# Quantised self-attention: masked query copies shared by four heads, and the softmax factor taken in the rounding instruction

### Which function is being tuned?

```python
def _fq(x, delta, zp, n_bits):
    xi = _round_ste(x / delta) + zp
    xq = jnp.clip(xi, 0.0, 2.0 ** n_bits - 1.0)
    return (xq - zp) * delta

def _attn(x, ctx, wq, wk, wv, wo, bo, dq, dk, dv, dw):
    ...                                   # b=2, n=m=1024, H=16, DH=16
    sim = jnp.einsum('bhid,bhjd->bhij', _fq(q, dq, 128.0, 8), _fq(k, dk, 128.0, 8)) * SCALE
    attn = jax.nn.softmax(sim, axis=-1)
    out = jnp.einsum('bhij,bhjd->bhid', _fq(attn, dw, 0.0, 8), _fq(v, dv, 128.0, 8))
    out = out.transpose(0, 2, 1, 3).reshape(b, n, D)
    return out @ wo + bo

h1 = _ln(x, ln1_g, ln1_b)
x = _attn(h1, h1, a1_wq, a1_wk, a1_wv, a1_wo, a1_bo, d_q1, d_k1, d_v1, d_w1) + x
```

### What was edited?

The masked copies of a half of the heads are four instead of eight: copy e holds the rows of head e and those of head e+4, and the matmul takes 64 of the 128 rows, of which only one head's 16 are not zero. Two sets of copies alternate between tiles. GpSimd makes four instructions of two copies for each tile, after the roundings of heads 5, 7, 9 and 11. The product of the reciprocal and one over the step is no longer computed on VectorE; GpSimd's rounding takes both as its two scalars.

```diff
+        quarter16 = sb("quarter16", [P, HH // 2], BF16)
...
-        QM = et_all[:, 0:S].bitcast(BF16).rearrange("p (h q) -> p h q", h=H)
+        QM = et_all[:, 0:S].bitcast(BF16).rearrange("p (s f e q) -> p s f e q", s=2, f=DC, e=HH // 2)
...
-            def sa_mask(t, pair):
-
-                h, half = 2 * pair, 2 * pair // HH
-                g.tensor_tensor(QM[:, h:h + 2, :], QT1[:, half, t * P:(t + 1) * P].unsqueeze(1).broadcast_to((P, 2, P)),
-                                head_of16[:, h % HH:h % HH + 2].unsqueeze(2).broadcast_to((P, 2, P)), ALU.mult).then_inc(signal("sa_qm"), 1)
+            def sa_mask(t, half, e):
+
+                g.tensor_tensor(QM[:, t % 2, half, e:e + 2], QT1[:, half, t * P:(t + 1) * P].unsqueeze(1).broadcast_to((P, 2, P)),
+                                quarter16[:, e:e + 2].unsqueeze(2).broadcast_to((P, 2, P)), ALU.mult).then_inc(signal("sa_qm"), 1)
...
             def sa_round(k):
-                pool.wait_ge(signal("sa_fac"), k + 1)
+                pool.wait_ge(signal("sa_rec"), k + 1)
                 if k >= SAN:
                     pool.wait_ge(*landed(k - SAN))
-                g.tensor_scalar(RB[k % SAN], EX[:, k % SAB, :], rfac[:, k % SAB:k % SAB + 1], 1.0, ALU.mult, ALU.mult).then_inc(signal("sa_rn"), 1)
+                g.tensor_scalar(RB[k % SAN], EX[:, k % SAB, :], rrec[:, k % SAB:k % SAB + 1], inv[:, 3:4], ALU.mult, ALU.mult).then_inc(signal("sa_rn"), 1)
...
-            for pair in range(H // 2):
-                sa_mask(0, pair)
+            for n in range(4):
+                sa_mask(0, n // 2, n % 2 * 2)
...
-                if h % 2 and t < T - 1:
-                    sa_mask(t + 1, h // 2)
+                if h in (5, 7, 9, 11) and t < T - 1:
+                    sa_mask(t + 1, (h - 5) // 4, (h - 5) % 4)
...
-                if h % 2 == 0:
-                    pe.wait_ge(signal("sa_qm"), k // 2 + 1)
+                half, rows_ = h // HH, slice(h % HH // 4 * 64, (h % HH // 4 + 1) * 64)
+                if h % HH == 0:
+                    pe.wait_ge(signal("sa_qm"), 4 * t + 2 * half + 2)
                 for c in range(2):
                     at = t // TB * S + c * 512
-                    mm = pe.matmul(sa_bank[k % SAS][:, c, :], QM[:, h, :], KT1[:, h // HH, at:at + 512], start=True, stop=True)
+                    mm = pe.matmul(sa_bank[k % SAS][:, c, :], QM[rows_, t % 2, half, h % 4, :], KT1[rows_, half, at:at + 512], start=True, stop=True)
...
+            link(v.tensor_reduce(mx[:, 0, 0:4], head_of[:].rearrange("p (i e) -> p e i", e=4), AX, ALU.add))
+            link(v.tensor_copy(quarter16[:], mx[:, 0, 0:4]))
...
-            def sa_factor(k):
-                dve.wait_ge(signal("sa_rec"), k + 1)
-                v.tensor_scalar(rfac[:, k % SAB:k % SAB + 1], rrec[:, k % SAB:k % SAB + 1], inv[:, 3:4], None, ALU.mult).then_inc(signal("sa_fac"), 1)
...
-                if 0 <= k - REC_LAG < SAH:
-                    sa_factor(k - REC_LAG)
```

More of the change, by code:

```diff
@@ L200, in program @@
         rrec = sb("rrec", [P, SAB])
-        rfac = sb("rfac", [P, SAB])
         SP = ps("SP", [P, NG, 512])
```

### What did one profiled run look like?

One profiled execution on the slowest core, in us unless ns is written; L12 is line 12 of the kernel. 1 busy time (PEld: TensorE's weight loads), 2 busy tenths in 40 slices (PEclk: granted clock), 3 DMA queues, 4 the chain that ended last, 5 costly groups with the idle time before them and its releaser, 6 DMA issues.

```text
span 1276.2 us, 19550 instructions
## 1 busy us (share of the span) xinstructions
PE 1006.7 (79%) x6991; PEld 583.4 (46%) x6991; DVE 873.3 (68%) x1465; ACT 703.1 (55%) x1384; POOL 600.5 (47%) x566
## 2 busy tenths in 40 slices
PE   4888878888899998777777777777745665799998
PEld 3656655565566665222232223322223443465565
DVE  2777999999722134788889999899846898412211
ACT  2456666565422224788888888888843454211110
POOL 2254353544500000688898889898842555200000
PEclk7789999999999999666667666667566777899999
DMA  7710001010000010397887887878850000000000
GB/s 200 186 12 1 1 22 51 18 50 1 1 1 1 0 67 1 85 163 160 160 166 160 162 161 166 159 159 172 153 97 1 1 1 1 1 17 1 16 16 17
DMA packets 308299, 89.49 MB, mean 70 GB/s; under 512 B 292396, under 2 KB 306670, under 8 KB 307950
## 3 DMA queue, kind: packets, MB, share of 16 engines
q1 hardware_dynamic: 308205, 88.28, 32.8%
HBM read 16.31 MB, written 4.83 MB: 17 GB/s over the span
## 4 chain that ended last, share of the span: by engine, by line
PE 35%; DVE 21%; POOL 17%; issue 15%; DMA 6%; POOLq 3%; ACT 3%; SPq 1%; DVEq 0%; ACTq 0%
POOL E L519 11%; PE MP L765 9%; PE SP L885 9%; DVE nmx L1435 6%; PE SP L786 4%; DVE mx L1218 4%; DVE sm L1235 3%; POOLq L444 3%; PE SP L814 2%; DMA AT<-E 2%; POOL ET L509 2%; DVE X L1257 2%; PE MP L700 2%; DMA QTr<-E 1%; DVE X L1262 1%
## 5 line engine op out<-in xcount | busy, mean ns | idle before, releaser
L519 POOL TENSOR_SCALAR E<-hT,rfac 128x1024 uint8<-128x1024 f32 x256 | 287.3, 1124 | 52.8 <-DVE rfac L1443 46.5
L1435 DVE TENSOR_REDUCE nmx<-SP 128x1 f32<-128x1024 f32 x171 | 207.7, 1215 | 14.9 <-PE SP L836 14.2
L1095 ACT ACTIVATE hT<-SP,nms 128x1024 f32<-128x1024 f32 x171 | 190.6, 1115 | 5.6
L836 PE MATMUL SP<-kq,ET 128*128 128x512 bf16 x342 | 149.8, 534 | 16.7 <-ACT hT L1095 12.9
L1001 ACT ACTIVATE ET<-TP 128x512 f32<-128x512 f32 (+3 forms) x192 | 95.4, 525 | 98.1 <-PE TP L667 97.5
L442 POOL TENSOR_TENSOR E<-E,rec 128x1232 f32<-128x1232 f32 x32 | 72.7, 2273 | 118.5 <-DVE rec L1240 85.4
L1218 DVE TENSOR_REDUCE mx<-SP 128x16 f32<-128x1232 f32 x64 | 91.4, 1428 | 41.5 <-PE SP L648 32.3
L442 POOL TENSOR_TENSOR hT<-hT,rec 128x1232 f32<-128x1232 f32 x32 | 73.2, 2287 | 90.1 <-DVE rec L1240 64.5
L885 PE MATMUL SP<-XT,big 128*128 128x512 f32 x256 | 110.6, 593 | 1.5 <-ACT XT L955 1.5
L1435 DVE TENSOR_REDUCE nmx<-TP 128x1 f32<-128x1024 f32 x85 | 103.3, 1215 | 8.5 <-PE TP L836 8.5
L509 POOL TENSOR_TENSOR ET<-kq,head_of 128x256 bf16<-128x256 bf16 x128 | 78.2, 614 | 48.3 <-DVE V L1428 48.3
(11 more groups left out here) (223 smaller groups left out, 2069.8 us busy)
## 6 DMA issues: line engine op xcount, KB each, us to landing
X<-in_x SPq DMA_DIRECT2D x4, 512.0 KB, 6.8
big<-in_L_xattn_W SPq DMA_DIRECT2D x2, 1024.0 KB, 9.8
scratch<-AT SPq DMA_DIRECT2D x4, 512.0 KB, 2.7
A<-scratch SPq DMA_DIRECT2D x2, 1024.0 KB, 5.4
big<-in_L_xattn_ff_w SPq DMA_DIRECT2D x1, 2048.0 KB, 7.5
out<-X SPq DMA_DIRECT2D x4, 512.0 KB, 2.9
w_L_xattn_ff_w<-in_L_xattn_ff_w SPq DMA_DIRECT2D x1, 1024.0 KB, 7.5
AT<-E SPq DMA_TRANSPOSE x64, 2.8
```

The source lines that it names most:

```text
L519: g.tensor_scalar(RB[k % SAN], EX[:, k % SAB, :], rfac[:, k % SAB:k % SAB + 1], 1.0, ALU.mult, ALU.mult).then_inc(signal("sa_rn"), 1)
L836: mm = pe.matmul(sa_bank[k % SAS][:, c, :], QM[:, h, :], KT1[:, h // HH, at:at + 512], start=True, stop=True)
L1095: s.activation(EX[:, i, :], sa_bank[k % SAS].rearrange("p a n -> p (a n)"), ACT.Exp, bias=nms[:, i:i + 1], scale=sim_reg, accum_out=rsum[: ...
L1435: v.tensor_reduce(nmx[:, k % SAB:k % SAB + 1], sa_bank[k % SAS].rearrange("p a n -> p (a n)"), AX, ALU.max, negate=True).then_inc(signal(" ...
```

### How fast was the old version?

| | before |
|---|---|
| time, median of 3 runs | 1276.46 us (1274.03 to 1280.0) |
| the profiled execution, own time | 1277.9 us |
| the profiled execution, span | 1276.2 us |
| busy share of the span | PE 79%, PEld 46%, DVE 68%, ACT 55%, POOL 47% |
| self-attention, first to last maximum (L1435) | 519.4 to 935.2 us |
| maximum, L1435, DVE, 128x1 from 128x1024 f32 | x256, mean 1215 ns |
| scores, L836, PE, 128x512 bf16 | x512, means 534 and 557 ns |
| product of two tensors, L442, POOL, 128x1232 f32 | mean 2273 ns |
| granted TensorE clock from 519 to 948 us | 0.63 to 0.64 |
| DMA share from 519 to 948 us | 79.4% |

### What was expected?

The prediction saw no single bound on the self-attention, with ScalarE's pace untouched and its 43 us of idle time as the ceiling. Two fifths of that gave 1276.5 - 17 = 1259 us, range 1243 to 1274 us.

### Did it help?

Slower: a run takes 1.1% more time than it did.

The changed kernel took 1289.99 us (median of 4 runs, 1288.09 to 1294.01), the kernel before beside it 1275.24 us. The ratio is 1.0113, with a 95% interval of 1.0076 to 1.0151: slower by 1.1%, where a gain of 1.4% was forecast. The profiled execution took 1290.97 us, its span is 1289.3 us.

A forecast was written before the change was run, and what follows sets the result against it.

The forecast's parts named there:

- I expect no gain from the 64 rows: Self-attention score matmuls: halving the rows gains nothing, as each matmul still streams 512 columns.
- expected transposes to start earlier: Self-attention: about 0.2 us less from exponential to rounding, up to 0.6 us behind a mask, so TensorE's queue stalls less.
- ACT's pace, which the change does not touch: Self-attention: ScalarE starts unstalled steps 1.45 us apart, so its 256 steps alone need 371 us.
- The sum, 17 us: Self-attention: two fifths of ScalarE's 43 us idle time would be gained; late transpose landings keep the remainder.
- The way named to the slow side: GpSimd's two-scalar rounding might take 1.89 us, the kernel about 1370 us; chance 0.06 for slower by over 0.5%.

The follow-up runs named there:

- e2: Kernel before with only the factor moved from VectorE into GpSimd's two-scalar rounding: 1270.12 us, ratio 0.9968.
- e3: Kernel before with only the score matmuls taken over 64 rows: 1289.93 us, ratio 1.0097.
- e5: Changed kernel with the new small buffer placed last: 1277.47 us, ratio 1.0002 to the kernel before.
- e7: Changed kernel with scores over all 128 rows and the small buffer placed last: 1266.04 us, ratio 0.9922 to the kernel before.
- e1: Changed kernel with score matmuls over all 128 rows again: 1277.59 us, ratio 1.0018 to the kernel before.
- e4: Changed kernel with the rounding's second scalar a constant, 255.0: 1285.23 us, ratio 1.0076 to the kernel before.
- e6: Kernel before with 32 unused bytes a partition ahead of the transpose buffers: 1285.73 us, ratio 1.0087.

### Why was the prediction wrong?

The prediction named the stage, the work that leaves VectorE and GpSimd, and the size of what leaves. It went wrong because one side effect of the diff was judged free and another was not seen at all; each cost about as much as the rest of the change gains.

**The main cause: two side effects, each worth 11 to 14 us.** The parts of the change that were meant to save work do save it: with the score matmuls put back to 128 rows and the new small buffer placed behind the others, the kernel takes 1266.04 us, 0.9922 of before (0.9906 to 0.9939). The scores over 64 rows, which hold TensorE's granted clock at 0.50, cost 0.97% when made alone in the kernel before (1289.93 us). The small buffer ahead of `E` and the transpose targets was tried in the kernel before as 32 unused bytes in its place: each transpose then takes 1.49 us of the DMA engines instead of 1.32, at a cost of 0.87% (1285.73 us). Summed, -0.78 + 0.97 + 0.87 = 1.06%, and 1.13% was measured. Taken out of the changed kernel one at a time they give 1277.59 us (the rows) and 1277.47 us (the buffer) for its 1289.99. In the profiled executions the self-attention, from first to last maximum, took 415.9 us before and 424.3 changed, 424.8 with the rows alone, 421.4 with the unused bytes alone, and 402.9 in the changed kernel without the two.

**"I expect no gain from the 64 rows: each matmul streams the same 512 columns."** This is the first step that failed. The columns are the same, but the clock is not. With 64-row scores alone the granted clock was 0.50 from 545 to 935 us, 5 tenths in each slice of the self-attention; with 128 rows 0.65, since it rose now and then. One such rise in the kernel before, to 1.00 from 748.5 to 753.5 us, came behind the matmuls that end a tile (745.14 to 747.20 us) and the scores that TensorE then caught up on. Windows of the kernel before around it, then of the changed kernel around the end of another tile:

```profile
core 0: us, PE busy (x) PEld busy (x) DVE busy (x) ACT busy (x) POOL busy (x), PEclk, DMA share, GB/s
739.00:746.00 7.00, 5.66 (x44) 2.58 (x43) 6.50 (x14) 6.44 (x16) 7.00 (x8) 0.50 0.79 152
747.00:753.00 6.00, 3.82 (x43) 1.97 (x41) 5.23 (x13) 3.52 (x10) 3.63 (x5) 0.88 0.58 130
754.00:761.00 7.00, 5.10 (x43) 1.49 (x42) 6.78 (x16) 6.66 (x15) 6.50 (x8) 0.59 0.91 183
```

```profile
695.00:702.00 7.00, 7.00 (x46) 2.87 (x44) 5.15 (x8) 5.37 (x14) 5.59 (x7) 0.50 0.81 155
702.00:709.00 7.00, 6.50 (x43) 1.81 (x42) 6.00 (x12) 5.16 (x12) 5.65 (x6) 0.50 0.74 141
```

TensorE is busy for all of 695 to 702 us in the changed kernel, and the clock still does not rise. What it costs is seen in the timelines of TensorE, where it catches up: in the kernel before, first a score pair at the low clock and then steps at the high one, and in the changed kernel steps at the low clock:

```profile
738.46 1.03 PE L836 MATMUL SP<-kq,ET 128*128 128x512 bf16 x2 [0.23 <-ACT hT L1095]
...
748.10 0.73 PE L836 MATMUL SP<-kq,ET 128*128 128x512 bf16 x2
748.67 0.35 PE L845 MATMUL MP<-V,ET 128*128 128x16 f16 x8
748.87 0.59 PE L836 MATMUL SP<-kq,ET 128*128 128x512 bf16 x2
```

```profile
703.56 1.03 PE L836 MATMUL SP<-kq,ET 64*128 64x512 bf16 x2
704.52 0.38 PE L845 MATMUL MP<-V,ET 128*128 128x16 f16 x8
704.84 1.03 PE L836 MATMUL TP<-kq,ET 64*128 64x512 bf16 x2
```

At the low clock two score matmuls take 1.03 us, over all 128 rows (738.46) and over 64 (703.56): the fewer rows do not make a matmul longer, they keep the clock low (0.50 for 0.65). Scores and values of a step follow each other in 0.77 us before (748.10 to 748.87) and in 1.28 us after (703.56 to 704.84). In the changed kernel ScalarE can take a step in 1.32 us, so at 1.28 us a delay of TensorE is hardly ever made up; in the kernel before VectorE takes 1.45 us (both are read further down). This last link is read from the traces and not shown by a run: no run holds the clock low with all rows in use.

How busy TensorE is by its records does not tell by itself whether the clock rises. With 64-row scores alone it was busy for 342 of 390 us and stayed at 0.50, with 128 rows for 288 and rose now and then. Part of the 342 comes of the low clock itself (1.03 us for a score pair at 0.50, 0.59 us in the rise), but the changed kernel was busy for 7.00 of 7 us and did not rise either. In these kernels the rows in use decided it.

**What was not in the prediction: the place of the new small buffer.** It stands ahead of the rounded probabilities and the transpose targets. In the changed kernel a transpose takes 1.49 us of the 16 DMA engines instead of 1.32, and lands in 3.3 us instead of 2.8. With 32 unused bytes a partition in its place in the kernel before, a transpose takes 1.49 us too (the share times the stretch of 390 us over the transposes in it, 0.904 x 390 / 236) and lands in 3.1 to 3.4 us. With the small buffer placed last, the changed kernel is back at 1.30 us (0.801 x 390 / 241) and 2.7 to 2.8. So a few bytes ahead of its buffers set whether a transpose takes 1.30 or 1.49 us; why was not shown. Since TensorE has the values of step k-6 behind the scores of step k in one queue, a late landing delays the next scores, and from there the maximum and the exponentials. How much of the 0.87% goes this way is open: with the unused bytes alone TensorE's waits for transposes rose only from 82.0 to 84.8 us between 545 and 935 us, and the clock was 0.62 instead of 0.65. The prediction had this queue and expected transposes to start earlier; it took their length as given.

**"ACT starts its steps 1.45 us apart ... ACT's pace, which the change does not touch."** Wrong as read. The 1.45 us were VectorE's pace: maximum, reciprocal and factor overlap slightly and fill them, and ScalarE just kept up. VectorE in the kernel before, and two of ScalarE's steps there that stand closer, behind an extra instruction that had held it up:

```profile
701.42 1.21 DVE L1435 TENSOR_REDUCE nmx<-SP 128x1 f32<-128x1024 f32 x1
702.56 0.15 DVE L1439 RECIPROCAL rrec<-rsum 128x1 f32<-128x1 f32 x1
702.74 0.21 DVE L1443 TENSOR_SCALAR rfac<-rrec,inv 128x1 f32<-128x1 f32 x1
702.87 1.22 DVE L1435 TENSOR_REDUCE nmx<-TP 128x1 f32<-128x1024 f32 x1
```

```profile
580.95 0.19 ACT L1091 ACTIVATE nms<-nmx 128x1 f32<-128x1 f32 x1
...
582.27 0.19 ACT L1091 ACTIVATE nms<-nmx 128x1 f32<-128x1 f32 x1
```

VectorE starts its maxima 1.45 us apart, and ScalarE can do 1.32. With the factor gone, two of its steps stand 1.32 us apart as well (643.59 and 644.91 us in the kernel with both side effects out). A row without a gap ahead of it does not show whose pace it is when two engines have nearly the same.

**The sum, 17 us as two fifths of the 43 us that ScalarE idled ahead of the scaled maximum.** Mis-sized, and in the wrong place: with both side effects out the gain is 0.78%, 9.9 us, and none of it is idle time of ScalarE, which waited for the maximum for 38.9 us between 545 and 935 us there and for 35.9 us in the kernel before. What got shorter is the step without a stall, 1.45 to 1.32 us. The factor alone, moved in the kernel before, brings 0.32% (1270.12 us, 0.9968 with an interval of 0.9943 to 0.9992); the rest, by difference, comes with the four masked copies, which were not run alone. The stalls stayed: TensorE waited for transposes for 28.3 + 22.8 + 17.1 + 13.4 = 81.6 us between 545 and 935 us in the kernel with both side effects out, and for 27.1 + 22.7 + 18.6 + 13.6 = 82.0 us in the kernel before.

**The way named to the slow side, a rounding that costs more with two scalars in memory.** Right in kind, far off in size: 1200 ns instead of 1124, not 1890. With a constant for the second scalar the rounding is back at 1123 ns and the changed kernel still takes 1285.23 us, 0.76% more than before (0.53 to 0.99%), so it does not explain the loss.

### What carries over to other kernels?

Before a matmul is cut to fewer rows "for free", look at the granted clock of the stretch. Here it moved between 0.50 and 1.00, 0.65 on the mean, and scores over 64 rows alone held it at 0.50, which cost 0.97% of the time. A small new buffer is not free either: 8 bytes a partition ahead of the transposes' source and targets went with 1.49 us of the DMA engines a transpose, and the same buffer placed last with 1.30 us and 12.5 us less time. So put small new ones last, and compare the length of the same transfers before and after. When two engines show the same pace with no gaps, compare the sums of their instructions (here 1.58 us a step on VectorE and 1.51 us on ScalarE) and look for steps in which one of them runs faster, before calling one the limit.

### What did the runs show of the hardware?

- Scores over 64 of 128 rows (two 512-column bf16 matmuls a step) kept the granted clock at 0.50 in each kernel that had them; over 128 rows it was 0.62 to 0.66 in the same stretch, in five kernels. TensorE was busier in the former (342 against 288 us of 390). At 0.50 two such matmuls took 1.03 us with either number of rows.
- SBUF-to-SBUF transposes of 128x1024 16-bit elements took 1.29 to 1.32 us of all 16 DMA engines in the five kernels with nothing new ahead of their source and targets (before, e2, e3, e5 and e7), and 1.49 to 1.52 us in the four with something there: the new buffer of 8 bytes a partition (the changed kernel, e1 and e4) or 32 unused bytes (e6). Whether the place of the source or of the targets matters was not tried, nor other sizes.
- GpSimd's multiplication of 128x1024 elements with rounding to 8 bits took 1121 to 1124 ns with one scalar from memory and one constant, and 1197 to 1203 ns with both from memory.
